# Last layer, first pass: one-hot tiles made by ScalarE in the middle layers and loaded, and vector weights packed into 64 columns

## The edit

Layer 3's vector weights lose their zero columns: the x product and the y and z product used to write the same 128 columns, one adding to the other, and now each writes 64 columns of its own. The 588 one-hot tiles (three per group) are made by ScalarE as relu(1 - |key - place|) in layers 1 and 2, in every second group of each, stored to HBM and loaded again in the first pass of layer 3, four groups ahead, where VectorE no longer compares. The addition of the border rows on VectorE now stands ahead of the first group.

```diff
-        weight("val_x", 128, 128)
-        weight("val_yz", 128, 128)
+        weight("val_x", 128, 64)
+        weight("val_yz", 128, 64)
...
-        weight("lin_x", 128, 128)
-        weight("lin_yz", 128, 128)
+        weight("lin_x", 128, 64)
+        weight("lin_yz", 128, 64)
...
+        def turned_of(l, g):
+
+            return (l - 1) * (GROUPS // 2) + g // 2 if g % 2 == 0 and g < GROUPS else None
...
+            def keys_for_turned(l):
+                def stage(g):
+                    q = turned_of(l, g)
+                    if q is None:
+                        return
+                    if q >= 2:
+
+                        sp.wait_ge(s.turned_made, q - 1)
+                    sp.dma_start(W.turned_keys[:, q % 2].rearrange("p t n -> p (t n)").rearrange("p (t n) -> p t n", n=P),
+                                 keys16.rearrange("(g t w n) -> w g t n", t=GROUP, w=2, n=P)[1][q, 0:3, :]
+                                 .partition_broadcast(P)).then_inc(turned_keys_in[q % 2], 16)
+                return stage
+
+            def keep_turned(l):
...
+                    sp.wait_ge(s.turned_made, q + 1)
+                    sp.dma_start(turned_rows[q], W.turned[:, q % 2].rearrange("p t n -> p (t n)")).then_inc(turned_kept[q % 2], 16)
...
-                unrolled(ALL_GROUPS, [(0, scalars(l))])
+                unrolled(ALL_GROUPS, [(0, scalars(l)), (2, keys_for_turned(l)), (6, keep_turned(l))])
...
-                def dst_keys(g):
...
+                def turned_rows_in(g):
+                    b = g % DEPTH
+                    if g >= DEPTH:
+
+                        sp.wait_ge(s.dst_rows_mm, 2 * (g - DEPTH) + 2)
+                    sp.dma_start(T.turned[:, b].rearrange("p t n -> p (t n)"), turned_rows[g]).then_inc(turned_in[b], 16)
...
+            def turned_for_last(l):
+                def stage(g):
+                    q = turned_of(l, g)
+                    if q is None:
+                        return
+                    b = q % 2
+
+                    act.wait_ge(turned_keys_in[b], 16 * (q // 2 + 1))
+                    if q >= 2:
+
+                        act.wait_ge(turned_kept[b], 16 * (q // 2))
+                    for t in range(3):
+                        e = q * GROUP + t
+                        act.activation(W.turned[:, b, t, :], W.turned_keys[:, b, t, :], ACT.Abs, bias=place[:, e:e + 1],
+                                       scale=-1.0).then_inc(act_own, own.step())
+
+                    act.wait_ge(act_own, own.n)
+                    act.activation(W.turned[:, b], W.turned[:, b], ACT.Relu, bias=unity[:], scale=-1.0).then_inc(s.turned_made, 1)
+                return stage
...
-                unrolled(ALL_GROUPS, [(-1, rows_by_y0(l)), (-3, hidden_out(l))])
+                unrolled(ALL_GROUPS, [(-1, rows_by_y0(l)), (0, turned_for_last(l)), (-3, hidden_out(l))])
...
-                        pe.wait_ge(s.dst_turned, g + 1)
+                        pe.wait_ge(turned_in[g % DEPTH], 16 * (g // DEPTH + 1))
...
-                        nc.tensor.matmul(o[:, 164:292], t1[:, t, 128:256], wt["val_x"][:], start=True, stop=False)
-                        last = nc.tensor.matmul(o[:, 164:292], t1[:, t, 256:384], wt["val_yz"][:], start=False, stop=True)
+                        nc.tensor.matmul(o[:, 164:228], t1[:, t, 128:256], wt["val_x"][:], start=True, stop=True)
+                        last = nc.tensor.matmul(o[:, 228:292], t1[:, t, 256:384], wt["val_yz"][:], start=True, stop=True)
...
-                        nc.tensor.matmul(o[:, 64:192], t2[:, t, 128:256], wt["lin_x"][:], start=True, stop=False)
-                        last = nc.tensor.matmul(o[:, 64:192], t2[:, t, 256:384], wt["lin_yz"][:], start=False, stop=True)
+                        nc.tensor.matmul(o[:, 64:128], t2[:, t, 128:256], wt["lin_x"][:], start=True, stop=True)
+                        last = nc.tensor.matmul(o[:, 128:192], t2[:, t, 256:384], wt["lin_yz"][:], start=True, stop=True)
...
-                def first_turned(g):
-                    if g == 2:
-                        border_rows()
...
-                unrolled(GROUPS, [(-1, m1), (0, m2), (-5, first_turned), (2, edge_out), (-5, others_turned)])
+                border_rows()
+                unrolled(GROUPS, [(-1, m1), (0, m2), (2, edge_out)])
```

More of the change, by code:

```diff
@@ L131, in build @@
         keys16 = dram("keys16", (TILES * 2 * P,), I16)
+        turned_rows = dram("turned_rows", (GROUPS, P, 3 * P))
         x = sb("x", [P, SLOTS, DIM])
@@ L249, in build @@
             "h_done", "h_kept0", "h_kept1",
-            "turns_out", "gd_out", "fourth_in0", "fourth_in1", "border_keys_in", "border_turned", "border_mm", "border_rows_out", "border_added", "border_kept", "dst_keys_in0", "dst_keys_in1", "dst_turned", "dst_rows_mm",
+            "turns_out", "gd_out", "fourth_in0", "fourth_in1", "border_keys_in", "border_turned", "border_mm", "border_rows_out", "border_added", "border_kept", "turned_made", "dst_rows_mm",
             "scores_turned", "scores_in_sbuf", "scan_ready", "scan_turned", "scan_free", "scores_shifted")}
@@ L259, in build @@
         put = [sem(f"put{c}") for c in range(CHAINS)]
+        turned_keys_in = [sem(f"turned_keys_in{b}") for b in range(2)]
+        turned_kept = [sem(f"turned_kept{b}") for b in range(2)]
+        turned_in = [sem(f"turned_in{b}") for b in range(DEPTH)]
         border_in = [sem(f"border_in{i}") for i in range(len(PARTS))]
@@ L308, in window_views @@
             v.got = fore[:, 0:DEPTH * GROUP * DIM].rearrange("p (b t c) -> p b t c", b=DEPTH, c=DIM)
+            v.turned_keys = fore[:, 2560:2944].bitcast(I16).rearrange("p (b t n) -> p b t n", b=2, n=P)
+            v.turned = fore[:, 2944:3712].rearrange("p (b t n) -> p b t n", b=2, n=P)
             return v
@@ L333, in l3_views @@
             v.rows = fore[:, 0:3200].rearrange("p (b t c) -> p b t c", b=AHEAD, c=DIM)
-            v.keys = fore[:, 3200:4224].bitcast(I32).rearrange("p (b t n) -> p b t n", b=2, n=P)
-            v.turned = fore[:, 4224:5248].rearrange("p (b t n) -> p b t n", b=2, n=P)
+            v.turned = fore[:, 3200:3200 + DEPTH * 3 * P].rearrange("p (b t n) -> p b t n", b=DEPTH, n=P)
             v.w = g(2, GROUP, 224)
@@ L501, in _ @@
                 wload(wt[name + "_x"][64:128, 32:64], a[key][64:128])
-                wload(wt[name + "_yz"][0:64, 64:96], a[key][64:128])
-                wload(wt[name + "_yz"][64:128, 96:128], a[key][64:128])
+                wload(wt[name + "_yz"][0:64, 0:32], a[key][64:128])
+                wload(wt[name + "_yz"][64:128, 32:64], a[key][64:128])
             sp.wait_ge(zero_made, 1)
@@ L603, in _ @@
                 barrier(sp, "sp")
-                unrolled(ALL_GROUPS, [(0, scalars(l))])
+                unrolled(ALL_GROUPS, [(0, scalars(l)), (2, keys_for_turned(l)), (6, keep_turned(l))])
+                for b in range(2):
+                    sp.wait_ge(turned_kept[b], l * 16 * (GROUPS // 4))
                 barrier(sp, "sp")
@@ L638, in _ @@
                                  .rearrange("o n -> (o n)").partition_broadcast(P)).then_inc(s.border_keys_in, 16)
-                for g in range(2):
-                    dst_keys(g)
-                    rbf(g)
+                for g in range(DEPTH):
+                    turned_rows_in(g)
+                    if g < 2:
+                        rbf(g)
                 for i, (k0, k1) in enumerate(PARTS):
@@ L646, in _ @@
                                  T.border[:, k0:k1]).then_inc(s.border_kept, 16)
-                unrolled(GROUPS, [(0, lambda g: rbf(g) if g >= 2 else None), (-2, lambda g: dst_keys(g) if g >= 2 else None), (5, keep_h)])
+                unrolled(GROUPS, [(0, lambda g: rbf(g) if g >= 2 else None), (-DEPTH, lambda g: turned_rows_in(g) if g >= DEPTH else None), (5, keep_h)])
                 sp.wait_ge(s.h_kept0, 16 * (GROUPS // 2))
@@ L1102, in _ @@
                 barrier(act, "act")
-                unrolled(ALL_GROUPS, [(-1, rows_by_y0(l)), (-3, hidden_out(l))])
+                unrolled(ALL_GROUPS, [(-1, rows_by_y0(l)), (0, turned_for_last(l)), (-3, hidden_out(l))])
+                act.wait_ge(act_own, own.n)
+                act.sem_inc(act_own, own.reset())
                 barrier(act, "act")
@@ L1533, in dst_rows @@
                         window = pe.snap(held[(2 * h + t) % 16], min_val=0, max_val=WINDOWS - 1)
-                        last = nc.tensor.matmul(gd[:, t * DIM:(t + 1) * DIM], T.turned[:, g % 2, at + t, :],
+                        last = nc.tensor.matmul(gd[:, t * DIM:(t + 1) * DIM], T.turned[:, g % DEPTH, at + t, :],
                                                 skip[:, bass.ds(window, 1), 0:DIM].rearrange("p o c -> p (o c)"),
```

## The computation

```python
m_s, m_v = src_table[src] + dst_table[dst]             # 64 scalars, 32 vectors per edge
w = rbf @ W_rbf                                        # 16 -> 224
f_s, f_v = cg_product(m_s, m_v, y0, y1, w)             # 96 scalars, 128 vectors
alpha = f_s @ W_alpha ... ; val_s = f_s @ Ws_val       # logits and values
val_v = einsum("eci,cd->edi", f_v, Wv_val)             # 128 -> 32, for x, y, z
...                                                    # gate, second product with w2
lin_s = g_s @ Ws_vlin
lin_v = einsum("eci,cd->edi", g_v, Wv_vlin)            # 128 -> 32, for x, y, z
```

## The kernel as it stood

| what | value |
|---|---|
| time, median of 3 runs | 7217.97 us (7207.09 to 7229.31) |
| the profiled execution: its own time | 7206.8 us |
| its span | 7205.1 us, granted clock 0.95 |
| PE, DVE, ACT, POOL busy, share of the span | 93%, 87%, 53%, 65% |
| layer 3, first pass, 5100 to 5400 us: PE, PEld, DVE, ACT, POOL busy | 296.77, 269.18, 291.94, 235.10, 227.91 us |
| granted clock, DMA share there | 1.00, 0.47 |
| one-hot compares on DVE (L2416) | 588, median 280 ns |

### Profiler output for the unedited kernel

One profiled execution on the slowest core, in us unless ns is written; L12 is line 12 of the kernel. 1 busy time (PEld: TensorE's weight loads), 2 busy tenths in 40 slices (PEclk: granted clock), 3 DMA queues, 4 the chain that ended last, 5 costly groups with the idle time before them and its releaser, 6 DMA issues. The chain is left out here.

```text
span 7205.1 us, 114848 instructions
## 1 busy us (share of the span) xinstructions
PE 6719.9 (93%) x33476; PEld 4527.7 (63%) x33476; DVE 6246.3 (87%) x17166; ACT 3812.2 (53%) x10252; POOL 4681.8 (65%) x3510
## 2 busy tenths in 40 slices
PE   6999999997899999989999994999999999998488
PEld 3454444444555555555555563888888888887366
DVE  6999999996599888868888875999999999998794
ACT  3555545553333333343333332777777777776485
POOL 2888888885277777637777752777777777774000
PEclk7999999997699999989999996999999999999797
DMA  7999999999222222212222222444444444443363
GB/s 232 177 178 176 176 176 173 176 175 201 66 65 65 65 65 66 58 38 68 68 69 69 68 53 61 93 96 98 96 96 98 96 97 98 95 99 74 101 193 98
DMA packets 551912, 777.02 MB, mean 108 GB/s; under 512 B 97217, under 2 KB 402662, under 8 KB 551046
## 3 DMA queue, kind: packets, MB, share of 16 engines
q0 software_dynamic: 319680, 417.36, 34.8%
q1 hardware_dynamic: 227382, 351.69, 16.0%
q10 hardware_dynamic: 4240, 0.64, 0.1%
HBM read 468.42 MB, written 300.92 MB: 107 GB/s over the span
## 5 line engine op out<-in xcount | busy, mean ns | idle before, releaser
L695 POOL DMA_INDIRECT fore<-node_table,src_i x1664 | 1715.7, 1031 | 655.1 <-issue 503.5
L1656 DVE TENSOR_TENSOR work<-work 128x128 f32<-128x128 f32 (+6 forms) x4915 | 2006.8, 435 | 61.9 <-DMA work<-src_sum 27.7
L805 POOL DMA_INDIRECT fore<-src_table,put_i x784 | 1357.4, 1731 | 448.9 <-ACT fore L1143 268.2
L762 POOL DMA_INDIRECT src_sum<-work,put_i x808 | 1298.8, 1607 | 385.4 <-issue 175.9
L1400 PE MATMUL bank<-work 128*128 128x384 f32 (+1 forms) x3328 | 1201.4, 504 | 15.5 <-DVE work L1656 15.5
L1400 PEld LDWEIGHTS bank<-work 128*128 128x128 f32 x3328 | 604.4, 191 | 694.9 <-issue 311.4
L964 ACT ACTIVATE work<-bank 64x512 f32<-64x512 f32 x416 | 246.1, 591 | 1434.0 <-PE bank L1367 1434.0
L1656 DVE TENSOR_TENSOR work<-work,bank 128x384 f32 (+6 forms) x2068 | 893.6, 432 | 81.8 <-issue 72.5
L1352 PE MATMUL bank<-work 128*128 128x480 f32 x1616 | 746.3, 595 | 2.2 <-DVE work L1656 2.0
L1381 PEld LDWEIGHTS bank<-w_fc,work 64*128 64x128 f32 x3328 | 532.9, 188 | 237.5 <-issue 225.4
L1381 PE MATMUL bank<-w_fc,work 64*128 64x192 f32 x3328 | 656.4, 338 | 5.4 <-ACT work L964 5.4
(11 more groups left out here) (277 smaller groups left out, 12745.4 us busy)
## 6 DMA issues: line engine op xcount, KB each, us to landing
edge_h<-work SPq DMA_DIRECT2D x196, 320.0 KB, 2.6
work<-edge_h SPq DMA_DIRECT2D x196, 320.0 KB, 3.4
work<-keys SPq DMA_DIRECT2D x196, 256.0 KB, 6.1
fore<-in_dst_row SPq DMA_DIRECT2D x196, 256.0 KB, 3.6
fore<-node_table,src_i POOLq DMA_INDIRECT x1664, 2.6
work<-in_edge_attr SPq DMA_DIRECT2D x196, 128.0 KB
src_sum<-work SPq DMA_DIRECT2D x4, 6240.0 KB, 37.8
work<-src_sum SPq DMA_DIRECT2D x100, 240.0 KB, 4.4
```

Source lines behind the costliest of these rows:

```text
L695: return pool.indirect_dma_start(dst, None, table, bass.IndirectOffsetOnAxis(ap=idx, axis=0), bounds_check=bound, oob_is_err=True)
L762: pool.indirect_dma_start(src_sum[t], bass.IndirectOffsetOnAxis(ap=put_i[:, e:e + 1], axis=0), E.run[:, g % 2, t * 480:(t + 1) * 480], Non ...
L805: pool.indirect_dma_start(T.rows[:, b, t, :], None, src_table, bass.IndirectOffsetOnAxis(ap=put_i[:, e:e + 1], axis=0), compute_op=ALU.add ...
L1656: return V_.tensor_tensor(o, p, q, op)
```

## A guess before measuring

It took TensorE, nearly full at a granted clock of 1.00, to pace the last layer's first pass: 7218 - 5 (ends of bursts) - 3 (VectorE) + 4 (middle layers) = 7214 us, range 7180 to 7236.

## Timing with the edit

The edit cost 24.0% of the run time.

The changed kernel took 8949.38 us (median of 8, 8938.38 to 8959.49) against 7219.68 us before (median of 8): 1.2395 times as long, 95% interval 1.2381 to 1.2408, or 1730 us more. The forecast was 7214 us, with a range of 7180 to 7236.

The account below looks back on a forecast made before the run.

Parts of the forecast that it names:

- Halving the columns of the vector products: First pass of the last layer: four narrower vector products per tile leave TensorE's cadence alone, 0 us, 20 us at most.
- What the step said of the slot: First pass, last layer: a 64-column product already takes a 128-column one's slot, about 0.22 us, filled by the next tile's load.
- ends of bursts: First pass, last layer: the only place where narrower products might save, 20 us at most, entered as 5 us less.
- TensorE paces the pass and waits for nobody: First pass, last layer: TensorE, 296.8 of 300 us busy at clock 1.00, waits only for its own instruction stream.
- The one-hot tiles, no longer compared on VectorE: First pass, last layer: VectorE loses 588 compares, 165 us busy, off the pacing engine; 0 to 10 us less, 3 entered.
- the middle layers, where ScalarE makes them: Middle layers: about 1.4 us new ScalarE work in 196 groups fits 3.5 us idle; 0 to 5 us more, 4 entered.
- The strongest way to slower: Keys land late, ScalarE stalls, VectorE then TensorE lose 0.5 us in each of 196 groups: about 7316 us; slower, chance 0.10.

## Review

### Why the prediction was wrong

The main cause of the measured outcome is TensorE's granted clock in the first pass of the last layer. When that pass starts, TensorE has been little busy and its clock is at 0.50 of full (1.2 of 2.4 GHz). With vector products of 128 columns the clock is at 1.00 within about 40 us and the pass takes 2114 us; with products of 64 columns it never rises, and the pass takes 3838 us. The 1724 us between them are all but 6 of the 1730 us measured. Why 64 columns do not raise the clock is open: the runs show that they do not, and that 128 do.

**Halving the columns of the vector products should leave TensorE's cadence alone: 0 us, 20 us at most.** This step failed, by its silent condition: the granted clock of 1.00 was read from the kernel before and taken over, as if it belonged to the pass and not to the products streamed in it. With the narrow products put alone into the kernel before, the time was 8938.67 us (one run). With the changed kernel streaming 64 zero columns beside the 64 real ones it was 7227.29 us, 1.0011 of before (0.9998 to 1.0023). What the step said of the slot, the time from one product's weight load to the next, was nearly true at either clock. At the full clock a run whose widths changed along the pass took 5.33 us per half group of two tiles with narrow products, in the first such stretch, and 5.42 with wide ones: the slots inside a burst of products stayed at 0.22 us and only the last one shrank, to 0.17. The prediction allowed 20 us for these ends of bursts; by the two stretches they would be 0.09 x 392 = 35 us, an estimate, were nothing else in the way. At half the clock the slots were 0.43 us instead of 0.22, alike for the scalar product and both vector products. The Trainium skill says, in "TensorE: Matmul & The Clock Gate", section "LDWEIGHTS (loading the stationary operand)", that the time of a weight load goes with its columns and not its rows; the trace agrees, loads of 96 and of 128 rows and 128 columns following each other by the same 0.22 us.

**TensorE paces the pass and waits for nobody.** Right, and misleading. In the slow pass TensorE is busy for 500.00 of 500 us, more than before (494.73), and does 2183 matmul records instead of 3979. A busy share says nothing of the clock, and an engine that never waits can still be one that runs at half its rate. The Trainium skill, on the page "TensorE: Matmul & The Clock Gate", section "Why this matters for your kernels", advises to keep TensorE continuously busy to get the full clock. Here it was busy for 3834 of 3839 us and stayed at 1.2 GHz, so the measurement decides: what it was busy with made the difference too. The Trainium skill also says, on the page "TensorE: Matmul & The Clock Gate", in "Part 4: PE-mode transpose", that transposes do not count as busy for the clock as other products do. They are 12 of the 43 matmul records of a half group in every kernel here, and no run varied them, so their part in it is open.

**The one-hot tiles, no longer compared on VectorE: 0 to 10 us less; the middle layers, where ScalarE makes them: 0 to 5 us more.** This held as far as it can be told. With the wide products put back and only the one-hot part left, the kernel took 7231.46 us, 1.0010 of before (0.9995 to 1.0026); the two terms were not told apart. VectorE was 20 us less busy in each 500 us of the pass and nothing came of it, as TensorE set the pace. ScalarE's new work was undersized, 3 x 0.39 + 0.62 = 1.8 us per group concerned and not 1.4, but it fitted: in layer 1 ScalarE's idle time before the hidden product shrank from 3.5 to 2.7 us per group, by the rows between 2000 and 2800 us. The kernel before had 519.9 us idle before 150 hidden activations there, the kernel after has this:

```profile
L998 ACT ACTIVATE work<-bank 64x512 f32<-64x512 f32 x150 | 88.7, 591 | 403.8 <-PE bank L1423 403.8
```

**The strongest way to slower: target numbers that reach ScalarE late in the middle layers, 7316 us.** The wrong rival. It named a wait, and TensorE, which paced the slow pass, waited for no other engine in it between 4800 and 8200 us. That the clock could be lost was not among the rivals at all, though the trace of the kernel before has it at 0.50 to 0.63 just ahead of the pass and rising with the pass's own products:

```profile
4420.00:4460.00 40.00, 18.88 (x53) 11.97 (x52) 5.56 (x20) 6.35 (x21) 10.12 (x10) 0.50 0.29 81
4460.00:4500.00 40.00, 17.84 (x78) 13.84 (x78) 13.59 (x41) 9.36 (x25) 27.33 (x23) 0.63 0.55 136
4500.00:4540.00 40.00, 33.26 (x235) 28.88 (x236) 32.29 (x85) 25.45 (x73) 33.60 (x22) 0.90 0.44 66
4540.00:4580.00 40.00, 39.53 (x318) 35.52 (x317) 38.84 (x96) 31.76 (x96) 30.18 (x19) 1.00 0.51 103
```

These are the start and end in us, the length, the busy time and records of TensorE, its weight loads, VectorE, ScalarE and GpSimd, then the granted clock, the DMA share and GB/s.

The products that did not raise the clock did keep it. In one run with the widths changed along the pass, products of 64 columns throughout ran for a stretch of some 300 us at 1.00, once wider ones had brought the clock up. With only the first 28 of 392 half groups wide, the rest of the pass ran at 1.00 and the kernel took 7249.44 us, 1.0034 of before (1.0015 to 1.0054). In one run a pause of 11 us was put into a narrow stretch: the clock fell to 0.50 and stayed there for 280 us of uninterrupted work, until value products of 128 columns came, with the linear products still narrow. After the same pause in a wide stretch the full clock was back some 5 us after TensorE resumed. Whether wide linear products alone would raise it was not tried.

### What to carry to other kernels

Before taking work off TensorE, look at the granted clock of the stage and of what stands before it: where the stage is entered at half the clock, the leaner stream may be one that never brings it up, and the loss is then a large part of the stage and not of the ops removed. Where products of 64 and of 128 columns start at the same distance, as here at 0.22 us, the columns are nearly free, so removing them has little to win and the clock to lose. After such a change compare records per microsecond and the clock, not busy shares, and if a lean stream is wanted, open the stage with wide products, and again behind each pause. In this kernel that gave back the clock but no gain: 7249.44 us against 7219.68 before the change.

### What the runs showed of the hardware

- Two stable states for the same stream: the narrow products ran for 3838 us at 0.50 in one kernel and for 1900 us at 1.00 in another, both with TensorE all but fully busy.
- Products of 64 real and 64 zero columns were enough: with them the granted clock came to 1.00, within 20 us of the start of the pass.
- At the full clock the narrow pass ran into a second limit. With the first 28 half groups wide and the rest narrow, VectorE waited 128.1 us for gathered rows, TensorE waited 60.2 us for VectorE, and TensorE did 7.90 records per us over 1900 us, against 7.95 with wide products and 7.95 before. GpSimd, which gathers them, was busy or issuing for all but 18 of 1850 us, which points to it as that limit; no run tests it. It was as full with the one-hot part and wide products (1589.7 us busy and 260.6 issuing), where TensorE kept the pace of before. Whether the narrow products would win their 35 us with the one-hot part left out was not tried.
- GpSimd's gathers took longer in every kernel with the one-hot part, and also, at half the clock, in the one with narrow products alone (2018 ns). Common to all of them is that VectorE was busy for less of the time. Below are rows of the kernel before and of the kernel with the one-hot part alone; the mean went from 1731 to 2032 ns at the same full clock, and the wait for ScalarE vanished. With wide products it cost nothing that can be measured, and no run tells why the gathers took longer.

```profile
L805 POOL DMA_INDIRECT fore<-src_table,put_i x784 | 1357.4, 1731 | 448.9 <-ACT fore L1143 268.2 <-issue 180.7
```

```profile
L839 POOL DMA_INDIRECT fore<-src_table,put_i x784 | 1593.0, 2032 | 238.9 <-issue 238.6 <-ACT fore L1199 0.3
```
